# A five-stage perceiver block on eight cores: router, context output and distance attention in another order

## The chip, the cores and the metric

The kernel runs on the 8 cores of one Trainium2 chip, two dies of four cores. Each core holds all 128 rows of one of two batch elements and works out the whole chain for them, except in the last two stages, where it works for the 32 rows that it writes. No core talks to another. The metric is the device time in microseconds of the slowest core.

## The reference

Five layers stand one after another, each added to x of its normed input (2 x 128 rows, 512 columns). The two that come first, cross-attention over a context of 2048 x 384 and a gated scan, are not touched. Of the other three what matters is

```python
# router: the best half of the rows attend to each other, 16 heads of 32
gate = sigmoid(x @ Wg); _, idx = top_k(gate, C)
q, k, v = (attn_in @ W for W in (Wq, Wk, Wv))        # attn_in = x[idx]
o = (softmax(q k / sqrt(dh)) v) @ Wo
out[idx] = o * gate[idx]
# context attention, one head over 2048 keys
weights = softmax((x @ Wq + bq) (ctx @ Wk + bk));  out = weights (ctx @ Wv + bv)
# distance attention, 16 heads of 32, causal
dot = q k;  vals = |q|^2 + |k|^2
scores = dot * dot / (vals - 2.0 * dot + 1e-6) + mask
out = (softmax(scores) v) @ w_out + b_out
# then 16 experts of 128 hidden columns, weighed by sigmoid gates
```

## The kernel before

Everything is written out by hand: one instruction stream for each engine, with semaphores between them. The order in the text is the order on the engine. The residual x lies in `X`; each stage puts it with an identity product (`rows_into`) into two banks of the matmul memory (`ROW_BANKS`), half the columns each, adds its own product on top (`add_product`), and `moments`/`normed` (lines 839 to 847) take mean and variance from there and write the normed `XN`. Every TensorE product is made by a helper, `mm` (line 1227) or `turn` (line 1252, a transposition), and ScalarE's copies by `copy` (line 560), so these lines name many things; the tile names tell them apart. `stay_warm(count, bank)` is `count` identity products whose result nobody reads. In the trace a float32 product appears as two records, two for each weight load too; a transposition as one.

Router. VectorE compares each row's gate with all others (`rank_gt`, `rank_eq`, lines 1047 and 1049) and writes the 0/1 choice `f_sel` in two equal copies (line 1052). TensorE gathers the rows with it (`f_xt`), makes queries and keys in two halves of the columns (`chosen_queries_and_keys`), ScalarE takes each half out (`f_qk`), TensorE turns it (`turn_queries_and_keys`), and VectorE writes keys and masked queries (`f_kt`, `f_qm`, lines 1063 and 1064). Then `chosen_scores` by halves, VectorE's maximum and difference (1074, 1075), ScalarE's exponential `f_p`, TensorE's turn, a copy of each half into `f_pt` (VectorE the first at line 1098, ScalarE the second), and `weigh_chosen` with the values `f_v`. VectorE divides by the sums (1080, 1081, 1090) into `f_o`, TensorE turns both halves, ScalarE copies them to `f_ot`, and the product with `fw_o` gives `f_y`, which the last product scatters into the residual's banks.

Context attention. The 2048 keys are four chunks; each is weighed by `weigh_chunk` into a bank of its own and VectorE adds them up with their weights in `c_o` (`add_chunk`, line 1133, 384 columns). TensorE puts X into its two banks, turns the three 128-column slices of `c_o` into bank 5, ScalarE copies them to `c_ot` at once, and the product with `cw_v` follows.

Distance attention. `a_qm` holds -2q, masked by head, for the core's 32 rows. Bank 7 takes `a_qm` times the keys, that is -2 dot, and ScalarE squares it with scale -0.5 (`a_d2`, line 784). Bank 2 takes the denominator: the epsilon, |q|^2, again -2 dot, and |k|^2. ScalarE inverts it by Ln and Exp (lines 787, 788) into `a_inv`, in two pairs of tiles; VectorE multiplies, masks and takes the maximum (1179 to 1182); ScalarE's exponential (791) and VectorE's division (1185, 1186) give the probabilities `a_p`. VectorE then adds the bias to the values (`a_v`, 1189), TensorE turns all four tiles into bank 0, VectorE copies them to `a_pt` (1191), and four products weigh the values. Each engine then takes half the heads out (`a_ot`). Between these TensorE turns `e_sel_raw` for the expert stage.

The loads come from one queue on SyncE, which waits for counts of TensorE's and VectorE's semaphores (`rows_ps`, `x_done`, `cs_ps`, `co_ps`) and issues the weights of the stages behind. POOL subtracts the rounded context (`cx_lo`, line 538) from the point at which `f_gate` is there, and adds two biases to X.

## Time and profile before

| | |
|---|---|
| time, median of 3 runs | 262.57 us (262.38 to 262.67) |
| the profiled execution, time | 260.65 us |
| its span on the slowest core | 258.8 us (all cores 258.4 to 258.8) |
| granted TensorE clock, every core | 1.00 |
| busy: TensorE / its weight loads | 248.9 / 201.4 us |
| busy: VectorE / ScalarE / GpSimd | 130.5 / 114.3 / 24.9 us |

The span runs from the first to the last instruction of a core; the profiled execution's time also holds what lies around it. Busy times of pipelined products overlap, so a busy TensorE isn't one at its peak. In a timeline each line is a run of like instructions: when the first starts, how long from there to the last one's end, engine, line of the code, operation, the tile written, the tiles read, shapes, count, and in brackets how long the engine stood idle before and what released it.

### The profile page before, as it was taken

The page shows a single profiled execution, that of the slowest core. Times are in us where ns is not written, and L with a number is a line of the kernel's source. Part 1 is how long each engine was busy: PE and PEld are TensorE (multiplying, and loading weights), DVE is VectorE, ACT ScalarE, POOL GpSimd, SP SyncE. Part 2 cuts the span into 40 slices and gives each one's busy share as a digit, 9 for nine tenths or more (in the row PEclk, how much of TensorE's full clock was granted, in tenths as well). Part 3 has the DMA queues.
Part 4 walks back from the last instruction along what each step waited for, and adds up shares of the span by engine and source line. Part 5 has one row for each costly group of instructions (what it writes and reads, how often), then busy time and mean ns, then how long its engine had stood idle before and what let it go on. Part 6 is the DMA issues. An engine that isn't in the chain of part 4 may idle for free.

```text
span 258.8 us, 4375 instructions; the slowest of 8 cores (258.4 to 258.8 us)
## 1 busy us (share of the span) xinstructions
PE 248.9 (96%) x1769; PEld 201.4 (78%) x1769; DVE 130.5 (50%) x268; ACT 114.3 (44%) x260; POOL 24.9 (10%) x33
## 2 busy tenths in 40 slices
PE   7999999999999999999999999799999999999996
PEld 7878889888887888888878668766698898695662
DVE  0569264656065686767413693636303461527422
ACT  1177456256352777767624428722422420125210
POOL 1000700000000000000003100095320000100000
PEclk9999999999999999999999999999999999999999
DMA  5996300000000400497899970460069589999000
GB/s 126 292 312 127 129 0 4 1 0 0 3 0 6 156 3 0 95 313 245 190 294 265 260 272 22 93 193 0 3 139 329 152 272 270 272 286 339 21 0 13
DMA packets 24018, 35.57 MB, mean 137 GB/s; under 512 B 4192, under 2 KB 10416, under 8 KB 24000
## 3 DMA queue, kind: packets, MB, share of 16 engines
q1 hardware_dynamic: 23568, 34.52, 46.5%
q10 hardware_dynamic: 432, 0.79, 0.9%
q8 instruction: 14, 0.23, 0.3%
q14 instruction: 4, 0.03, 0.0%
HBM read 35.24 MB, written 0.07 MB: 136 GB/s over the span
## 4 chain that ended last, share of the span: by engine, by line
PE 87%; DVE 7%; ACT 3%; issue 1%; POOL 0%; DVEq 0%; POOLq 0%; ACTq 0%
PE PS L1227 73%; PE PS L1252 11%; PE PS L1808 3%; DVE bn L839 1%; DVE XN L847 1%; DVE negmax L891 0%; ACT rstd L570 0%; DVE f_o L1090 0%; DVE mv L841 0%; DVE xn_own L847 0%; ACT rstd L571 0%; ACT probs L607 0%; ACT c_p L757 0%; DVE gate_junk L1041 0%; DVE f_sum L1080 0%
## 5 line engine op out<-in xcount | busy, mean ns | idle before, releaser
L855 DVE TENSOR_TENSOR kst<-PS,kst 64x512 fp32r<-64x512 f32 x32 | 22.0, 689 | 23.4 <-ACT kst L560 22.8
L560 ACT ACTIVATE kst<-PS 64x512 fp32r<-64x512 f32 x32 | 19.0, 594 | 13.1 <-PE PS L1227 12.7
L607 ACT ACTIVATE probs<-PS,negmax 128x512 f32<-128x512 f32 x32 | 21.6, 687 | 4.7 <-DVE negmax L894 4.7
L1227 PE MATMUL PS<-ident 128*128 128x128 f32 x132 | 21.1, 312 | 1.6 <-POOL ident L498 1.6
L1227 PEld LDWEIGHTS PS<-ident 128*128 128x128 f32 x132 | 19.1, 221 | 3.4 <-issue 1.6
L891 DVE TENSOR_REDUCE negmax<-PS 128x1 f32<-128x1024 f32 x16 | 19.2, 1218 | 2.0 <-PE PS L1227 2.0
L1227 PE MATMUL PS<-wkv_hi,ct_hi 128*128 128x512 f32 x48 | 19.1, 397 | 0.0
L1227 PE MATMUL PS<-wkv_lo,ct_hi 128*128 128x512 f32 x48 | 18.7, 390 | 0.0
L1227 PE MATMUL PS<-wkv_hi,ct_lo 128*128 128x512 f32 x48 | 18.7, 390 | 0.0
L1227 PE MATMUL PS<-ct_hi,wkv_hi 128*128 128x512 f32 x48 | 18.0, 396 | 0.3 <-DVE wkv_lo L855 0.3
L1227 PE MATMUL PS<-ct_lo,wkv_hi 128*128 128x512 f32 x48 | 17.9, 394 | 0.0
L1252 PE MATMUL PS<-ident,probs 128*128 128x128 f32 x128 | 17.7, 272 | 0.0
L1227 PE MATMUL PS<-ct_hi,wkv_lo 128*128 128x512 f32 x48 | 17.7, 390 | 0.0
L1252 PEld LDWEIGHTS PS<-ident,probs 128*128 128x128 f32 x128 | 15.3, 140 | 3.1 <-ACT probs L607 0.2
L538 POOL TENSOR_TENSOR cx_lo<-cx,cx_hi 128x1536 fp32r<-128x1536 f32 x4 | 13.7, 3434 | 31.8 <-ACT cx_hi L560 31.8
L901 DVE COPY probs_t<-PS 128x512 f32<-128x512 f32 x16 | 10.9, 687 | 9.7 <-PE PS L1252 9.7
L1227 PE MATMUL PS<-probs_t,vx 128*64 128x128 f32 x256 | 15.7, 276 | 0.0
L560 ACT ACTIVATE vx<-PS 128x512 f32<-128x512 f32 x14 | 8.4, 601 | 15.7 <-PE PS L1227 15.7
L1227 PEld LDWEIGHTS PS<-probs_t,vx 128*64 128x64 f32 x256 | 13.8, 137 | 1.5 <-issue 1.5
L1227 PE MATMUL PS<-kst,q_hi 128*128 128x512 f32 x32 | 14.3, 447 | 0.4 <-ACT probs L607 0.4
L560 ACT ACTIVATE probs_t<-PS 128x512 f32<-128x512 f32 x16 | 9.5, 602 | 8.1 <-PE PS L1252 8.1
L1227 PE MATMUL PS<-kst,q_lo 128*128 128x512 f32 x32 | 12.6, 393 | 0.0
(307 smaller groups left out, 466.2 us busy)
## 6 DMA issues: line engine op xcount, KB each, us to landing
e_val<-in_L_ffn_values SPq DMA_DIRECT2D x4, 1024.0 KB, 13.6
cx<-in_ctx SPq DMA_DIRECT2D x1, 3072.0 KB, 20.4
ctx_in<-in_ctx SPq DMA_DIRECT2D x3, 768.0 KB, 7.4
wq_x<-in_L_xattn_Wq SPq DMA_DIRECT2D x1, 1024.0 KB, 12.6
wo_x<-in_L_xattn_Wo SPq DMA_DIRECT2D x1, 1024.0 KB, 6.5
gwv<-in_L_attn_Wv SPq DMA_DIRECT2D x1, 1024.0 KB, 8.2
gwg<-in_L_attn_Wg SPq DMA_DIRECT2D x1, 1024.0 KB, 14.0
gwo<-in_L_attn_Wo SPq DMA_DIRECT2D x1, 1024.0 KB, 15.0
```

Of the source, the lines that this page charges most:

```text
L538: pool.tensor_tensor(cx_lo[:, here, :], cx[:, here, :], cx_hi[:, here, :].bitcast(F32), ALU.subtract).then_inc(cxlo_done, 1)
L560: return act.activation(out_ap, in_ap, ACT.Copy, scale=scale)
L607: act.activation(probs[:, j, :], PS[:, j, :], ACT.Exp, bias=negmax[:, n:n + 1], accum_out=sums[:, n, j:j + 1]).then_inc(exp_done, 1)
L839: ins = dve.bn_stats(bn[0:rows, c, :], PS[0:rows, ROW_BANKS[i][c], 0:W])
L847: dve.tensor_scalar(xn[:, half], PS[0:rows, ROW_BANKS[i][c], 0:W], mv[0:rows, 0:1], rstd[0:rows, :], ALU.subtract, ALU.mult).then_inc(xn_r ...
L855: return dve.tensor_tensor(out_ap, full, high.bitcast(F32), ALU.subtract)
L891: ins = dve.tensor_reduce(negmax2[:, n, i:i + 1], PS[:, 2 * i:2 * i + 2, :], AX.XY, ALU.max, negate=True)
L901: dve.tensor_copy(probs_t[n % 3][:, j, :], PS[:, TURN_BANKS[(NCH * n + j) % len(TURN_BANKS)], :]).then_inc(pt_dve, 1)
L1227: return pe.matmul(bank_ap, lhsT, rhs, start=first, stop=last)
L1252: return pe.transpose(out_ap, in_ap, ident[0:n, 0:n])
L1808: ins = pe.matmul(PS[tile(g, OWN), bank, 0:width], lhsT(g, k), rhs(g, k), start=k == 0, stop=k == slices - 1)
```

## The change

Seven edits, all behind 163 us of the trace.
1. `f_sel` is written in one instruction of 128x128, its source broadcast, in place of two of 128x64.
2. TensorE makes the first half's scores ahead of the second half's turn; the value slices 0 and 1 come together behind that turn.
3. VectorE works out the first half's sum and reciprocal ahead of the copy of the turned probabilities, not behind it.
4. The output product is cut in two: first half turned, warm product, first half's products, second half turned, second half's products.
5. The last context chunk is added in three slices of 128 columns; each slice is turned into a bank of its own, copied by ScalarE and multiplied by itself, with the two halves of X put in between. One warm product goes.
6. The denominator's bank no longer takes -2 dot. VectorE copies the dot product out of bank 7 (`a_dot`), adds it to the denominator by pairs, and ScalarE squares the copy.
7. The probabilities of the distance attention are turned by pairs into banks 0 and 2. ScalarE copies the first pair, VectorE the second, and the weighing is done by pairs. The e_sel turns stand ahead, and VectorE's addition for `a_v` stands between the two divisions.

```diff
--- before.py
+++ after.py
@@ -55,6 +55,7 @@
 XT_BANKS = {1: (6, 4), 3: (0, 2), 4: (0, 7)}
 XT_COUNT = {1: 2, 3: 4, 4: 6}
 WEIGHED_BANKS = (4, 5)
+COT_BANKS = (5, 6, 0)
 CQ_BANKS = (4, 5, 6, 7)
 CQK_BANKS = (2, 0, 3)
 MH, MDH = 16, 32
@@ -264,6 +265,7 @@
         a_v = at("a_v", VREG + 8192, [P, D])
         a_inv, a_d2, a_p, a_pt = (
             at(n, PREG + 16384 + 2048 * i, [P, KD, P]) for i, n in enumerate(("a_inv", "a_d2", "a_p", "a_pt")))
+        a_dot = at("a_dot", PREG + 36864, [P, KD, P])
         x_own = at("x_own", PREG + 26624, [OWN, D])
         xn_own = at("xn_own", PREG + 28672, [OWN, D])
         a_qp = at("a_qp", VREG + 28672, [P, D])
...
@@ -378,12 +379,13 @@
         co_ps, co_done, cot_ps, cot_done = (sem(n) for n in ("co_ps", "co_done", "cot_ps", "cot_done"))
 
         a_ps = sem("a_ps")
-        AXT_PS, AQP_PS, AQ_PS, AK_PS, ADOT_PS, ADEN_PS, AV_PS, APT_PS, AO_PS, AOP0_PS, AOP1_PS = range(1, 12)
+        AXT_PS, AQP_PS, AQ_PS, AK_PS, ADOT_PS, ADEN_PS, AV_PS, APT0_PS, APT1_PS, AO_PS, AOP0_PS, AOP1_PS = range(1, 13)
         a_act = sem("a_act")
-        AQM2_DONE, AK2_DONE, AD2_DONE = range(1, 4)
+        AQM2_DONE, AK2_DONE, AD2_DONE, APT0_DONE = range(1, 5)
+        aden_done = sem("aden_done")
         aexp_done, aot_act, aot_dve = sem("aexp_done"), sem("aot_act"), sem("aot_dve")
         a_dve = sem("a_dve")
-        AXT_DONE, AQP_DONE, AQM_DONE, AK_DONE, AV_DONE, APT_DONE, AOP_DONE = range(1, 8)
+        AXT_DONE, AQP_DONE, AQM_DONE, AK_DONE, ADOT_DONE, AV_DONE, APT1_DONE, AOP_DONE = range(1, 9)
         ainv_done, amax_done, ap_done = (sem(n) for n in ("ainv_done", "amax_done", "ap_done"))
 
         e_ps = sem("e_ps")
@@ -770,8 +772,9 @@
             act.activation(c_weight[:, :], c_nb[:, :], ACT.Exp, scale=-1.0, bias=c_nb_least[:, 0:1]).then_inc(cweight_done, 1)
             take_chunk_hi(2)
             take_chunk_hi(3)
-            act.wait_ge(cot_ps, 1)
-            copy(c_ot[:, :, :], by_tile(5, KC)).then_inc(cot_done, 1)
+            for d in range(KC):
+                act.wait_ge(cot_ps, d + 1)
+                copy(c_ot[:, d, :], PS[:, COT_BANKS[d], 0:P]).then_inc(cot_done, 1)
 
 
             inverse_root(4)
@@ -780,16 +783,18 @@
             act.activation(a_qm2[:, :, :, :], a_qm[:, :, :, :], ACT.Square).then_inc(a_act, 1)
             act.wait_ge(a_dve, AK_DONE)
             act.activation(a_k2[:, :, :], a_kt[:, :, :], ACT.Square).then_inc(a_act, 1)
-            act.wait_ge(a_ps, ADOT_PS)
-            act.activation(a_d2[:, :, :], by_tile(7, KD), ACT.Square, scale=-0.5).then_inc(a_act, 1)
-            act.wait_ge(a_ps, ADEN_PS)
-            for pair in PAIRS_OF_TILES:
-                link(act.activation(a_inv[:, pair, :], by_tile(2, KD)[:, pair, :], ACT.Ln))
+            act.wait_ge(a_dve, ADOT_DONE)
+            act.activation(a_d2[:, :, :], a_dot[:, :, :], ACT.Square, scale=-0.5).then_inc(a_act, 1)
+            for i, pair in enumerate(PAIRS_OF_TILES):
+                act.wait_ge(aden_done, i + 1)
+                link(act.activation(a_inv[:, pair, :], a_inv[:, pair, :], ACT.Ln))
                 act.activation(a_inv[:, pair, :], a_inv[:, pair, :], ACT.Exp, scale=-1.0).then_inc(ainv_done, 1)
             for m in range(KD):
                 act.wait_ge(amax_done, m // 2 + 1)
                 act.activation(a_p[:, m, :], a_p[:, m, :], ACT.Exp, bias=a_nmax[:, m:m + 1],
                                accum_out=a_sum[:, m:m + 1]).then_inc(aexp_done, 1)
+            act.wait_ge(a_ps, APT0_PS)
+            copy(a_pt[:, 0:2, :], by_tile(0, 2)).then_inc(a_act, 1)
             act.wait_ge(esel_in, 16)
             act.wait_ge(e_ps, ESELT_PS)
             copy(e_selt[:, :, :], by_tile(6, KD, EXP_N)).then_inc(e_act, 1)
@@ -1048,11 +1053,9 @@
                               accum_out=rank_gt[:, 0:1])
             link(dve.scalar_tensor_tensor(f_junk[:, 1, :], PS[:, 0, 0:P], gsel[:, 0:1], below[:, :],
                                           ALU.is_equal, ALU.mult, accum_out=rank_eq[:, 0:1]))
-            for i in range(2):
-                dve.tensor_scalar(f_sel[:, i, :], iota_key[:, 0:CAP], rank_gt[:, 0:1], rank_eq[:, 0:1], ALU.subtract,
-                                  ALU.is_equal).then_inc(sel_done, 1)
-
-            dve.wait_ge(sel_done, 2)
+            dve.tensor_scalar(f_sel[:, :, :], iota_key[:, 0:CAP].unsqueeze(1).to_broadcast([P, 2, CAP]), rank_gt[:, 0:1],
+                              rank_eq[:, 0:1], ALU.subtract, ALU.is_equal).then_inc(sel_done, 1)
+            dve.wait_ge(sel_done, 1)
             dve.tensor_scalar(f_gate[:, :, :], f_sel[:, :, :], gsel[:, 0:1], None, ALU.mult).then_inc(f_dve, 1)
             dve.wait_ge(f_ps, FXT1_PS)
             dve.tensor_copy(f_xt[:, 2:4, :, :], by_pair_of_copies(2)).then_inc(f_dve, 1)
@@ -1094,10 +1097,11 @@
 
             shifted(0, 7)
             shifted(1, 3)
+            dve.wait_ge(fexp_done, 1)
+            sum_inverse(0)
             dve.wait_ge(ft_ps, 1)
             dve.tensor_copy(f_pt[:, 0:2, :], by_tile(0, 2)).then_inc(fpt_dve, 1)
             dve.wait_ge(fexp_done, 2)
-            sum_inverse(0)
             sum_inverse(1)
             scaled_values(0, 4)
             scaled_values(1, 0)
@@ -1151,7 +1155,10 @@
             link(add_chunk(1))
             take_chunk_lo(3)
             link(add_chunk(2))
-            add_chunk(3).then_inc(co_done, 1)
+            dve.wait_ge(co_ps, NCH)
+            for d in range(KC):
+                dve.scalar_tensor_tensor(c_o[:, tile_cols(d)], PS[:, 4 + NCH - 1, tile_cols(d)], c_weight[:, NCH - 1:NCH],
+                                         c_o[:, tile_cols(d)], ALU.mult, ALU.add).then_inc(co_done, 1)
 
 
             moments(4)
@@ -1174,6 +1181,13 @@
                               ALU.add).then_inc(a_dve, 1)
 
 
+            dve.wait_ge(a_ps, ADOT_PS)
+            dve.tensor_copy(a_dot[:, :, :], by_tile(7, KD)).then_inc(a_dve, 1)
+            dve.wait_ge(a_dve, ADOT_DONE)
+            dve.wait_ge(a_ps, ADEN_PS)
+            for pair in PAIRS_OF_TILES:
+                dve.tensor_tensor(a_inv[:, pair, :], by_tile(2, KD)[:, pair, :], a_dot[:, pair, :], ALU.add
+                                  ).then_inc(aden_done, 1)
             for i, pair in enumerate(PAIRS_OF_TILES):
                 dve.wait_ge(ainv_done, i + 1)
                 link(dve.tensor_tensor(a_p[:, pair, :], a_d2[:, pair, :], a_inv[:, pair, :], ALU.mult))
@@ -1185,10 +1199,11 @@
                 link(dve.reciprocal(a_rinv[:, pair], a_sum[:, pair]))
                 dve.tensor_tensor(a_p[:, pair, :], a_p[:, pair, :], a_rinv[:, pair].unsqueeze(2).to_broadcast([P, 2, P]),
                                   ALU.mult).then_inc(ap_done, 1)
-            dve.wait_ge(a_ps, AV_PS)
-            dve.tensor_tensor(a_v[:, :], PS[:, 5, :], a_bv[:, :], ALU.add).then_inc(a_dve, 1)
-            dve.wait_ge(a_ps, APT_PS)
-            dve.tensor_copy(a_pt[:, :, :], by_tile(0, KD)).then_inc(a_dve, 1)
+                if i == 0:
+                    dve.wait_ge(a_ps, AV_PS)
+                    dve.tensor_tensor(a_v[:, :], PS[:, 5, :], a_bv[:, :], ALU.add).then_inc(a_dve, 1)
+            dve.wait_ge(a_ps, APT1_PS)
+            dve.tensor_copy(a_pt[:, 2:4, :], by_tile(2, 2)).then_inc(a_dve, 1)
             dve.wait_ge(a_ps, AO_PS)
             for j in range(HPT // 2, HPT):
                 here = slice(MDH * j, MDH * (j + 1))
@@ -1528,7 +1543,7 @@
             pe.wait_ge(gsel_done, 1)
             turn(PS[:, 0, 0:P], gsel[:, 0:1].to_broadcast([P, P])).then_inc(grow_ps, 1)
             stay_warm(4, 7)
-            pe.wait_ge(sel_done, 2)
+            pe.wait_ge(sel_done, 1)
             for half, bank in ((0, 5), (1, 2)):
                 pe.wait_ge(xn_ready, 4 + half)
                 if half:
@@ -1597,10 +1612,9 @@
             chosen_queries_and_keys(1, 0, range(2))
             turn_queries_and_keys(0, 5)
             chosen_queries_and_keys(1, 0, range(2, KD)).then_inc(f_ps, 1)
-            chosen_values((0,))
+            chosen_scores(0, 7)
             turn_queries_and_keys(1, 2)
-            chosen_scores(0, 7)
-            chosen_values((1,))
+            chosen_values((0, 1))
             pe.wait_ge(f_act, FSELT_DONE)
             chosen_scores(1, 3)
             chosen_values((2, 3)).then_inc(f_ps, 1)
@@ -1614,14 +1628,19 @@
             weigh_chosen(1, 0)
             rows_into(3, (1,))
             turn_chosen_output(0, 7)
-            turn_chosen_output(1, 2)
             stay_warm(1, 5)
             pe.wait_ge(fwo_in, 16)
-            for k in range(KD):
-                pe.wait_ge(fot_done, k // 2 + 1)
-                for c in range(2):
-                    ins = mm(PS[tile(c, CAP), 4, 0:W], f_ot[:, k, :], fw_o[:, k, HALVES[c]], k == 0, k == KD - 1)
-            ins.then_inc(fy_ps, 1)
+
+            def chosen_output_product(half):
+                pe.wait_ge(fot_done, half + 1)
+                for k in (2 * half, 2 * half + 1):
+                    for c in range(2):
+                        ins = mm(PS[tile(c, CAP), 4, 0:W], f_ot[:, k, :], fw_o[:, k, HALVES[c]], k == 0, k == KD - 1)
+                return ins
+
+            chosen_output_product(0)
+            turn_chosen_output(1, 2)
+            chosen_output_product(1).then_inc(fy_ps, 1)
             rows_into(3, (0,))
             pe.wait_ge(fy_done, 1)
             for c in range(2):
@@ -1704,15 +1723,23 @@
             weigh_chunk(2)
             weigh_chunk(3)
             pe.wait_ge(bias_added, 2)
-            rows_into(4)
-            pe.wait_ge(co_done, 1)
-            for d in range(KC):
-                ins = turn(PS[:, 5, tile(d)], c_o[:, tile(d)])
-            ins.then_inc(cot_ps, 1)
-            stay_warm(1, 4)
+            def turn_context_output(d):
+                pe.wait_ge(co_done, d + 1)
+                turn(PS[:, COT_BANKS[d], 0:P], c_o[:, tile(d)]).then_inc(cot_ps, 1)
+
+            def add_context_output(d):
+                pe.wait_ge(cot_done, d + 1)
+                add_product(4, lambda d: c_ot[:, d, :], cw_v, (d,), KC - 1)
+
+            rows_into(4, (0,))
+            turn_context_output(0)
+            rows_into(4, (1,))
+            turn_context_output(1)
             pe.wait_ge(cwv_in, 16)
-            pe.wait_ge(cot_done, 1)
-            add_product(4, lambda d: c_ot[:, d, :], cw_v, range(KC), KC - 1)
+            add_context_output(0)
+            turn_context_output(2)
+            add_context_output(1)
+            add_context_output(2)
 
 
 
@@ -1754,8 +1781,6 @@
             for m in range(KD):
                 ins = mm(PS[:, 7, tile(m)], query(a_qm, m), a_kt[:, m, :], True, True)
             ins.then_inc(a_ps, 1)
-            for m in range(KD):
-                mm(PS[:, 2, tile(m)], query(a_qm, m), a_kt[:, m, :], False, False)
             pe.wait_ge(a_act, AK2_DONE)
             mm(PS[:, 2, :], by_head, flat(a_k2[:, :, :]), False, True).then_inc(a_ps, 1)
 
@@ -1765,19 +1790,30 @@
             for c, half in enumerate(HALVES):
                 mm(PS[0:OWN, ROW_BANKS[5][c], 0:W], pick[:, :], X[:, half], True, False)
             pe.wait_ge(esel_in, 16)
-            stay_warm(2, 1)
-            for m in range(KD):
-                pe.wait_ge(ap_done, m // 2 + 1)
-                ins = turn(PS[:, 0, tile(m)], a_p[:, m, :])
-            ins.then_inc(a_ps, 1)
             for k in range(KD):
                 ins = turn(PS[:, 6, tile(k, EXP_N)], e_sel_raw[:, tile(k)])
             ins.then_inc(e_ps, 1)
-            stay_warm(2, 3)
-            pe.wait_ge(a_dve, APT_DONE)
-            for m in range(KD):
-                ins = mm(PS[:, 1, tile(m)], a_v[:, tile(m)], a_pt[:, m, :], True, True)
-            ins.then_inc(a_ps, 1)
+
+            def turn_own_probs(half, bank):
+                pe.wait_ge(ap_done, half + 1)
+                for m in range(2):
+                    ins = turn(PS[:, bank, tile(m)], a_p[:, 2 * half + m, :])
+                ins.then_inc(a_ps, 1)
+
+            def weigh_own(half):
+                for m in (2 * half, 2 * half + 1):
+                    ins = mm(PS[:, 1, tile(m)], a_v[:, tile(m)], a_pt[:, m, :], True, True)
+                return ins
+
+            turn_own_probs(0, 0)
+            stay_warm(2, 1)
+            pe.wait_ge(a_dve, AV_DONE)
+            pe.wait_ge(a_act, APT0_DONE)
+            weigh_own(0)
+            turn_own_probs(1, 2)
+            stay_warm(1, 3)
+            pe.wait_ge(a_dve, APT1_DONE)
+            weigh_own(1).then_inc(a_ps, 1)
             pe.wait_ge(awo_in, 16)
             stay_warm(3, 3)
             pe.wait_ge(aot_act, HPT // 2)
```

## Rows read from the trace of the kernel before

**Rows 1.** The page's part 2: granted clock of TensorE in 40 slices.
```profile
PEclk9999999999999999999999999999999999999999
```

**Rows 2.** Timeline, router's choice: start, us, engine, line, operation, out<-in, count [idle before].
```profile
166.86 0.54 DVE L1052 TENSOR_SCALAR f_sel<-iota_key,rank_gt,rank_eq 128x64 f32<-128x64 f32 x2
167.43 0.29 DVE L1056 TENSOR_SCALAR f_gate<-f_sel,gsel 128x128 f32<-128x128 f32 x1
...
167.45 1.16 PE L1227 MATMUL PS<-f_sel,XN 128*128 128x128 f32 x8 [0.50 <-DVE f_sel L1052]
```

**Rows 3.** Timeline, the router's scores around the second turn.
```profile
173.40 0.44 PE L1252 MATMUL PS<-ident,f_qk 128*128 128x128 f32 x2
...
173.68 1.00 PE L1227 MATMUL PS<-f_kt,f_qm 128*128 128x64 f32 x8
...
174.09 0.68 DVE L1064 TENSOR_TENSOR f_qm<-PS,head_scale 128x512 f32<-128x512 f32 x1
...
175.19 1.10 PE L1227 MATMUL PS<-f_kt,f_qm 128*128 128x64 f32 x8
```

**Rows 4.** Timeline, router's sums, weighed values and output.
```profile
177.72 0.42 DVE L1098 COPY f_pt<-PS 128x256 f32<-128x256 f32 x1 [0.50 <-PE PS L1252]
...
179.35 0.70 PE L1227 MATMUL PS<-X,ident 128*128 128x256 f32 x2
179.38 1.21 DVE L1090 TENSOR_TENSOR f_o<-PS,f_rinv 64x128 f32<-64x128 f32 x4
...
180.03 0.33 PE L1252 MATMUL PS<-ident,f_o 64*128 64x64 f32 x2
180.40 0.28 ACT L560 ACTIVATE f_ot<-PS 128x128 f32<-128x128 f32 x1 [1.82 <-PE PS L1252]
...
181.33 1.95 PE L1227 MATMUL PS<-fw_o,f_ot 128*64 128x256 f32 x16
...
183.33 0.38 ACT L560 ACTIVATE f_y<-PS 128x256 f32<-128x256 f32 x1 [2.03 <-PE PS L1227]
```

**Rows 5.** Timeline, the end of the context attention.
```profile
214.99 1.03 PE L1227 MATMUL PS<-X,ident 128*128 128x256 f32 x4
215.26 0.62 DVE L1133 SCALAR_TENSOR_TENSOR c_o<-PS,c_weight,c_o 128x384 f32<-128x384 f32 x1 [1.53 <-PE PS L1227]
...
215.93 0.55 PE L1252 MATMUL PS<-ident,c_o 128*128 128x128 f32 x3
...
216.51 0.49 ACT L560 ACTIVATE c_ot<-PS 128x384 f32<-128x384 f32 x1 [4.89 <-PE PS L1252]
...
217.15 2.83 PE L1227 MATMUL PS<-cw_v,c_ot 128*128 128x256 f32 x12 [0.45 <-ACT c_ot L560]
...
220.01 0.43 DVE L839 BATCH_NORM_STATS2 bn<-PS 128x6 f32<-128x256 f32 x1 [0.86 <-PE PS L1227]
```

**Rows 6.** Timeline, the distance attention from dot product to weighed values.
```profile
230.27 1.95 PE L1227 MATMUL PS<-a_kt,a_qm 128*128 128x128 f32 x16
231.36 0.60 ACT L784 ACTIVATE a_d<-PS 128x512 f32<-128x512 f32 x1 [0.67 <-PE PS L1227]
...
233.12 0.38 ACT L787 ACTIVATE a_inv<-PS 128x256 f32<-128x256 f32 x1 [1.16 <-PE PS L1227]
...
236.44 1.05 PE L1227 MATMUL PS<-X,pick 128*32 128x256 f32 x4
...
236.67 0.42 DVE L1186 TENSOR_TENSOR a_p<-a_p,a_rinv 128x256 f32<-128x256 f32 x1
...
237.71 0.42 DVE L1186 TENSOR_TENSOR a_p<-a_p,a_rinv 128x256 f32<-128x256 f32 x1
...
238.06 0.68 DVE L1189 TENSOR_TENSOR a_v<-PS,a_bv 128x512 f32<-128x512 f32 x1
...
239.46 1.12 PE L1227 MATMUL PS<-a_pt,a_v 128*128 128x128 f32 x8
...
240.61 0.56 ACT L560 ACTIVATE a_ot<-PS 32x128 f32<-32x128 f32 x2 [1.31 <-PE PS L1227]
```

More of the change, by code:

```diff
@@ L352, in perceiver_program @@
             sem(n) for n in ("kdec_done", "qmask_done", "gzero", "gs_ps", "gpt_done", "go_ps"))
-        gsig_done, gsq_done, guo_done, gvar_ps, grs_done, gy_done = (
-            sem(n) for n in ("gsig_done", "gsq_done", "guo_done", "gvar_ps", "grs_done", "gy_done"))
-        z_done, ez_done, gsel_done, grow_ps, sel_done = (
-            sem(n) for n in ("z_done", "ez_done", "gsel_done", "grow_ps", "sel_done"))
+        gsig_done, gsq_done, gvar_ps, grs_done, gy_done = (
+            sem(n) for n in ("gsig_done", "gsq_done", "gvar_ps", "grs_done", "gy_done"))
+        z_done, gsel_done, grow_ps, sel_done = (sem(n) for n in ("z_done", "gsel_done", "grow_ps", "sel_done"))
         f_ps = sem("f_ps")
```

## The prediction

> **What bounds the kernel now.** I read the page first: TensorE works in nearly every slice and its granted clock is 0.9 or more, written 9, in all forty [rows 1]; the clocks by core say 1.000 for each. Then the chain of waits from 163 us on, because every edit lies behind that point. It stays on TensorE through the large products and leaves it in short relays: TensorE makes something, VectorE or ScalarE takes it out of its bank, TensorE goes on. So an edit is worth what it takes out of a relay, or out of TensorE's own queue, and nothing where the other of the two is late next. Then the timeline of the three stretches touched: the router [rows 2 to 4], the end of the context attention [rows 5], the distance attention [rows 6]. The profiled execution took 260.65 us with a span of 258.8; the median of the runs is 262.57. The 1.9 us between them lie outside what the change touches, so I work out the difference in the trace and take it off the median.
>
> Some durations serve throughout. A VectorE operation on 128x128 took 0.29 and on 128x256 0.42 us [rows 2, 4], so 128 columns more cost 0.13. From the start of two transposes to their reader it was 0.37 (64 columns each [rows 4]), and 0.48 in the f_qk and a_p places (half a f_kt copy ahead of f_qm in [rows 3]). A product of 128x256 columns is two records 0.215 apart: sixteen records in column pairs took 1.72, and 0.28 later ScalarE could read (181.33 to 183.33 [rows 4]). Where one wait precedes the next TensorE instruction it starts 0.05 after the release (215.88 to 215.93); where two stand in a row, 0.14 (217.00 to 217.15) [rows 5]. That last reading is mine: both bounds, 0.05 and 0.14, stay.
>
> **Router, choice of rows.** Two 128x64 instructions become one of 128x128 [rows 2]. The pair ends at 167.40 and TensorE starts at 167.45, so it is on the path. One takes 0.31 by its line in the trace and the pair 0.54 because they overlap; one with 64 columns more is 0.31 + 0.07 = 0.38. It ends at 167.24: **-0.16**. Bounds 0.1 and 0.25 (if it took f_gate's 0.29). The Trainium skill (VectorE: DVE Perf Modes, "The perf-mode tier table") gives such fp32 tensor_scalar on SBUF twice the rate. By that the wide one would be 0.35 and the gain 0.19; f_gate's 0.29 for 128 columns, beside 0.42 for 256 out of PSUM, looks like the single rate [rows 2, 4].
>
> **Router, scores ahead of the second turn.** The first scores go before the second turn and the first value slice behind it. Before, that slice covered ScalarE's copy of the second half; now the scores do. They hold TensorE 0.93 us (eight records, 1.00 with their tail [rows 3]), the slice with its wait 0.52, so the turn moves by 0.41 from 173.40 to 173.81. Its follower, the masked queries, ended 1.37 after the turn's start (174.09 + 0.68 - 173.40 [rows 3]), so now at 175.18; TensorE has by then turned (0.28, 173.40 to 173.68), done two slices (0.86) and changed shape between full and half columns (about 0.1 before and after), which ends at 175.2. The second scores start at 175.23, against 175.19 [rows 3]: **+0.04**, bounds -0.1 and +0.15.
>
> **Router, sums.** The first sum and reciprocal (0.66 together) leave the place between f_pt and f_o for an earlier one. The copy of f_pt comes 0.1 later, f_o some 0.3 earlier (179.1 instead of 179.38), since its own product must come first. But TensorE works on X until 179.35 + 0.43 = 179.78 and can turn at 179.87, not 180.03 [rows 4]: 0.16 of the 0.3 arrive.
>
> **Router, output order.** Before: both turns, a warm product, eight column pairs from 181.33, f_y at 183.33 [rows 4]. Now: turn at 179.87, ScalarE at 180.24 for 0.28, four pairs from 180.66 (two waits), second turn at 181.65, ScalarE 182.02 to 182.30, four pairs from 182.35, f_y at 182.35 + 0.86 + 0.28 = 183.49. The second turn used to be hidden behind nothing but the warm product; now its whole relay of 0.70 stands between the two halves. The two last edits with the 0.16 together: **+0.16**, bounds 0 and +0.3. DMA, POOL: fw_o's wait is moved, not added; POOL's first subtraction follows f_gate and starts 0.16 earlier, with nothing waiting. The router comes to 0.0.
>
> **Context output by slices.** The last weighted addition, 0.62 for 384 columns, becomes three of 0.35 (0.62 less 0.27) that start some 0.28 apart: first slice ready at 215.61, the last at 216.17 instead of 215.88 [rows 5]. TensorE puts half of X in (0.43 from 214.99), turns slice 0 at 215.66, puts the other half in to 216.23 and turns slice 1. ScalarE gets slice 0 at 216.06 for 0.28, and the first product starts at 216.35 + 0.14 = 216.49. From there TensorE isn't let down: 0.86, turn of slice 2 (0.13), 0.86, 0.86, which ends at 219.20, and the second moments start 0.28 later, at 219.48. Before, 220.01 [rows 5]: **-0.53**. Before, X lay under the addition, then turns, a ScalarE copy of 0.49 and the warm product stood alone; what is left of that is one slice's relay. Bounds: -0.3 (a further 0.1 at each of the two later waits) and -0.7 (one wait only, slices 0.29 each). It needs VectorE and ScalarE free: both waited for this chain. What is late next is the norm's relay, which has the same four warm products in its shadow.
>
> **Distances.** Eight of the sixteen records from 230.27, at 0.112 each, go [rows 6]: the denominator's last product comes 0.90 earlier. In its place VectorE copies the dot product (0.69 for 512 columns, from 231.36) and adds it in two of 0.42. The sum is ready at 232.22 + 0.42 = 232.64, ScalarE's square of the copy ends at 232.7, so the first Ln starts at 232.74 instead of 233.12 [rows 6]: 0.38 of 0.90. The square now waits for VectorE, and behind it in ScalarE's queue stands only that Ln. The value product on TensorE also comes 0.90 earlier. The gain alone would be -0.38, and it is not additive:
>
> **Probabilities in two banks.** The first pair is normed at 237.09 - 0.38 = 236.71. TensorE ends the X product at 236.52 and the four e_sel turns at 236.87, turns the first pair then, ScalarE has it from 237.35 to 237.73, and the first two weighings run 237.87 to 238.33 (two waits). VectorE meanwhile adds a_v (0.68, moved ahead of the second norm): that norm ends at 237.92 instead of 237.75, hidden, because the second turn waits for TensorE until 238.33. VectorE copies at 238.81 for 0.42, the last weighings start at 239.28 and the readers 0.75 later (240.61 - 239.41 less four records of 0.112), at 240.03. Before 240.61 [rows 6]: **-0.58** for both edits together. Bounds: -0.3, if the first copy or the weighing is 0.3 later, and -0.95, if the second turn follows its norm at 237.97. So most of what the distances give is eaten here: what is late is the first half's relay, with its e_sel turns ahead.
>
> The loads of the end stage have landed: by the page's DMA part they take 13.6 us, and by the timeline the last e_val issue ends at 228 us and is read from 251 us on; neither their issue nor that of aw_o moves by more than 0.2 us. The sum is 0.0 - 0.53 - 0.58 = -1.1: 259.5 for the profiled execution, **261.45** for the median.
>
> **The rivals.**
> Full overlap. Each relay costs one wait, the second turn follows its norm, and the router keeps its 0.16: -0.16 - 0.7 - 0.95 = -1.8, 260.8 us. For it: all VectorE and ScalarE work here has idle time before it. Against: the weighing ahead of the turn is in TensorE's own order.
> Relays eaten. Each new hand-over costs 0.1 to 0.2 more than read here (there are two more in the router's output, two in the context, two in the attention), or the bounds' poor ends meet: +0.3 - 0.3 - 0.3 = -0.3, 262.3 us. This holds too if what the diff announces doesn't come about, that is if VectorE's slices or ScalarE's half copies end no earlier than the whole did. For it: the 0.14 readings. Against: the parts are shorter than the whole in every row.
> Slower: the clock. The change takes the warm product out of the context's relay. If the granted clock then fell from 2.4 to 1.2 GHz over the context's last product, its 2.83 us would take as much again less the latency, some 2.6 us [rows 5]: 261.45 + 2.6 = 264.1. It decides from the first slice of the clock row that isn't 9. Against: the clock held through the 0.5 us ahead of f_sel's product and the 0.45 ahead of cw_v's [rows 1, 2, 5], and the new gaps are shorter. The Trainium skill (TensorE: Matmul & The Clock Gate, "HAM oscillation — how this bites in real kernels") warns that an idle TensorE is throttled again. [...]
>
> **How the numbers follow.** Forecast (-1.5 to -0.7: 261.05 to 261.9) 0.62; full overlap 0.13; relays eaten 0.19, a third of it beyond 262.1; the clock 0.03; 0.03 for what I don't see. The range from 260.7 to 262.1 leaves out the best end of the full overlap, the worst of the relays, and the clock. The measurement can tell 0.2% (0.53 us) from no change. Faster by more, under 262.04: 0.81; within: 0.14; slower: 0.05.
>
> **What would show it.** One f_sel record of about 0.38; the second scores within 0.1 of where they stood against f_sel's product; f_y no earlier against the first f_ot turn than 3.3 us; the second bn of the context 0.5 sooner after the last weighing; first Ln 0.4 sooner after a_kt; the second a_p turn starting at the end of the first weighings, not of the norm; 9 in the clock row throughout. I am wrong if a new wait over 0.3 us shows on TensorE, if the second turn follows its norm directly, or if anything before 163 us moves.

## The result, and the profile after

The changed kernel takes 261.42 us in the median (261.22 to 262.48, 5 runs) against 262.57 before (262.14 to 263.72, 5 runs); the ratio is 0.9953, 95% interval 0.9938 to 0.9969. The prediction had 261.45 for this median, and 259.5 for the profiled execution, which took 261.22. The total fits better than its parts do, so the parts come first.

The page of the slowest core after, core 1 (span 259.5 us; cores 257.2 to 259.5), has one row that answers to [rows 1] with something new, the granted clock:

```profile
PEclk9999999999999999999999988999999999999999
```

In stretches of 2 us (busy time and count by engine, then clock, then share and rate of the DMA engines) core 1 shows where:

```profile
148.00:150.00 2.00, 2.00 (x19) 1.77 (x18) 2.00 (x5) 0.16 (x1) 0.00 (x0) 1.00 1.01 312
150.00:152.00 2.00, 2.00 (x8) 0.74 (x6) 1.93 (x5) 1.30 (x4) 0.00 (x0) 0.82 0.80 303
...
162.00:164.00 2.00, 2.00 (x10) 1.68 (x9) 0.33 (x2) 2.00 (x2) 0.00 (x0) 0.81 0.03 8
164.00:166.00 2.00, 2.00 (x15) 1.88 (x14) 1.31 (x4) 0.54 (x3) 0.00 (x0) 0.89 0.00 0
166.00:168.00 2.00, 1.21 (x11) 1.02 (x10) 1.54 (x5) 1.53 (x7) 0.00 (x0) 1.00 0.60 111
```

It is 0.81, between the two levels of 1.2 and 2.4 GHz, for about 15 us (150 to 165), in code that the change doesn't touch, with TensorE busy 2.00 of 2.00 us before it fell. Cores 0 to 3 had it for as long, cores 4 to 7 for under 4 us, and the mean clocks (0.978 to 0.989 on cores 0 to 3) show it in all five executions of the changed kernel. What it costs can be read: from the first product with the context (`PS<-ct_hi,wkv_hi`) to gate_junk it is 155.0 to 155.1 us on every core before, 157.0 to 157.2 after on cores 0 to 3 and 155.6 to 155.7 on 4 to 7. So the slowest core after carries 2.0 us that are not the change's.

Before, the profiled execution had the clock at 1.00 and took 260.65 us, and the other five took 262.14 to 263.72. Their clocks are not on record. That they are longer by 1.5 to 3.1 us would fit the same low clock, and is not shown to be it.

So I compare stages, from marker to marker within a trace, on cores with the full clock throughout the stage: before on cores 0, 1, 4 and 5, after on 4 to 7. The stages of one kernel stay within 0.03 us of their mean over such cores. The moment at which a core reaches the router differs by 0.4 to 1.4 us between the cores of an execution, mostly because the first context load ends at another time (the 155 us behind it are the same on every core before). On the later chips some executions, of the kernel before too, ran with a lower clock on some cores; the times below are of the others, and where one profile has such cores (context_only, cores 2 and 3), its stages are read on the other six.

| stage, us | before | after | step |
|---|---|---|---|
| choice: start of gate_junk to the product with f_sel | 3.38 | 3.19 | -0.19 |
| f_sel's product to ScalarE's f_y | 15.88 | 16.28 | +0.40 |
| router as a whole: gate_junk to first bn behind f_y | 20.51 | 20.72 | +0.21 |
| first bn behind f_y to the last weighted addition | 30.69 | 30.69 | 0 |
| last weighted addition to the second bn | 4.75 | 4.17 | -0.58 |
| second bn to a_kt | 9.33 | 9.32 | 0 |
| a_kt to the first a_ot | 11.27 | 10.72 | -0.55 |
| a_ot to the last addition for the output | 15.89 | 15.88 | 0 |

The three steps add up to -0.92 us. The router after, core 5, by TensorE's timeline (it answers to [rows 3, 4]; columns as there):

```profile
173.01 0.39 PE L1267 MATMUL PS<-ident,f_qk 128*128 128x128 f32 x2
173.33 1.08 PE L1242 MATMUL PS<-fw_v,f_xt 128*64 128x256 f32 x8
174.47 1.08 PE L1242 MATMUL PS<-f_kt,f_qm 128*128 128x64 f32 x8
...
178.65 0.70 PE L1242 MATMUL PS<-X,ident 128*128 128x256 f32 x2
179.28 0.33 PE L1267 MATMUL PS<-ident,f_o 64*128 64x64 f32 x2
179.54 0.49 PE L1242 MATMUL PS<-ident 128*128 128x128 f32 x2
180.07 1.08 PE L1242 MATMUL PS<-fw_o,f_ot 128*64 128x256 f32 x8
181.08 0.33 PE L1267 MATMUL PS<-ident,f_o 64*128 64x64 f32 x2
181.78 1.08 PE L1242 MATMUL PS<-fw_o,f_ot 128*64 128x256 f32 x8 [0.37 <-ACT f_ot L562]
```

Before, on core 5 as well, TensorE had to wait for the second half of f_o with its second turn, and the product came behind both:

```profile
180.65 0.33 PE L1252 MATMUL PS<-ident,f_o 64*128 64x64 f32 x2 [0.29 <-DVE f_o L1090]
```

After, between the two halves of the output product lie 0.70 us from the second turn to its reader, 0.37 of them idle. From the second scores to the first f_ot turn it is 179.28 - 174.47 = 4.81 us, and it was 4.84 before (175.19 to 180.03 [rows 3, 4]): the earlier sums haven't moved that turn. VectorE's timeline, and two lines of ScalarE's that are wanted below:

```profile
166.23 0.34 DVE L1056 TENSOR_SCALAR f_sel<-iota_key,rank_gt,rank_eq 128x128 f32<-128x128 f32 x1
...
178.38 1.21 DVE L1093 TENSOR_TENSOR f_o<-PS,f_rinv 64x128 f32<-64x128 f32 x4 [0.38 <-PE PS L1242]
```
```profile
179.65 0.28 ACT L562 ACTIVATE f_ot<-PS 128x128 f32<-128x128 f32 x1 [1.82 <-PE PS L1267]
181.45 0.28 ACT L562 ACTIVATE f_ot<-PS 128x128 f32<-128x128 f32 x1 [1.53 <-PE PS L1267]
```

f_o starts 3.91 behind the second scores instead of 4.19 [rows 3, 4], and now waits for TensorE. Its first half ends at about 178.98 (half of the 1.21), but TensorE is at the X product until 179.28. The f_sel instruction took 0.34.

The context after, core 5, TensorE and then ScalarE, answering to [rows 5]:

```profile
214.58 0.59 PE L1242 MATMUL PS<-X,ident 128*128 128x256 f32 x2
215.25 0.33 PE L1267 MATMUL PS<-ident,c_o 128*128 128x128 f32 x1
215.42 0.60 PE L1242 MATMUL PS<-X,ident 128*128 128x256 f32 x2
215.85 0.27 PE L1267 MATMUL PS<-ident,c_o 128*128 128x128 f32 x1
216.04 1.10 PE L1242 MATMUL PS<-cw_v,c_ot 128*128 128x256 f32 x4
216.98 0.27 PE L1267 MATMUL PS<-ident,c_o 128*128 128x128 f32 x1
217.09 1.89 PE L1242 MATMUL PS<-cw_v,c_ot 128*128 128x256 f32 x8
```
```profile
215.62 0.28 ACT L562 ACTIVATE c_ot<-PS 128x128 f32<-128x128 f32 x1 [4.41 <-PE PS L1267]
216.16 0.28 ACT L562 ACTIVATE c_ot<-PS 128x128 f32<-128x128 f32 x1 [0.27 <-PE PS L1267]
217.29 0.28 ACT L562 ACTIVATE c_ot<-PS 128x128 f32<-128x128 f32 x1 [0.85 <-PE PS L1267]
```

Only the first slice's relay is open; the other two copies lie under products, and no later product waits. The first product starts 0.14 behind ScalarE's end (215.90).

The distance attention, same core, TensorE and VectorE, answering to [rows 6]:

```profile
229.28 1.06 PE L1242 MATMUL PS<-a_kt,a_qm 128*128 128x128 f32 x8
...
235.89 0.44 PE L1267 MATMUL PS<-ident,a_p 128*128 128x128 f32 x2
236.16 0.61 PE L1242 MATMUL PS<-ident 128*128 128x128 f32 x4
236.89 0.68 PE L1242 MATMUL PS<-a_pt,a_v 128*128 128x128 f32 x4
237.41 0.38 PE L1267 MATMUL PS<-ident,a_p 128*128 128x128 f32 x2
237.63 0.39 PE L1242 MATMUL PS<-ident 128*128 128x128 f32 x2
238.31 0.71 PE L1242 MATMUL PS<-a_pt,a_v 128*128 128x128 f32 x4 [0.29 <-DVE a_pt L1206]
```
```profile
235.35 0.42 DVE L1200 TENSOR_TENSOR a_p<-a_p,a_rinv 128x256 f32<-128x256 f32 x1
...
236.48 0.42 DVE L1200 TENSOR_TENSOR a_p<-a_p,a_rinv 128x256 f32<-128x256 f32 x1
237.83 0.42 DVE L1206 COPY a_pt<-PS 128x256 f32<-128x256 f32 x1 [0.92 <-PE PS L1267]
```

The second norm (VectorE's division, L1200) ends at 236.90, its turn starts at 237.41, behind the first weighings.

### The profile page after: what moved, and what is told of

The parts are those of the page before. It is cut to its first block, busy times and chain, and to the rows that moved or that the text cites. A ratio compares the mean times of both kernels' runs of the same rounds, so it can differ in the third digit from the quotient of the medians.

```text
span 259.5 us, 4361 instructions; the slowest of 8 cores (257.2 to 259.5 us)
## 1 busy us (share of the span) xinstructions
PE 249.9 (96%) x1757; PEld 201.4 (78%) x1757; DVE 131.6 (51%) x272; ACT 114.9 (44%) x263; POOL 24.9 (10%) x33
## 4 chain that ended last, share of the span: by engine, by line
PE 88%; DVE 6%; ACT 2%; issue 1%; POOL 0%; DVEq 0%; POOLq 0%; ACTq 0%
PE PS L1242 74%; PE PS L1267 11%; PE PS L1844 3%; DVE bn L844 1%; DVE XN L852 1%; DVE negmax L896 0%; ACT rstd L572 0%; DVE mv L846 0%; DVE xn_own L852 0%; ACT rstd L573 0%; ACT probs L609 0%; ACT c_p L759 0%; DVE gate_junk L1046 0%; DVE c_pt_lo L860 0%; DVE gprob_t L1020 0%
## 5 line engine op out<-in xcount | busy, mean ns | idle before, releaser
L1242 PE MATMUL PS<-ident 128*128 128x128 f32 x128 | 20.0, 308 | 1.6 <-POOL ident L500 1.6
L1242 PEld LDWEIGHTS PS<-ident 128*128 128x128 f32 x128 | 18.3, 220 | 3.0 <-POOL ident L500 1.6
```

Of the source, the lines that this page charges most:

```text
L1242: return pe.matmul(bank_ap, lhsT, rhs, start=first, stop=last)
```

## The experiments

They ran on three chips: the three parts alone and best1 on one (kernel before 260.43 to 260.59 us), the dot product alone, the two banks alone and the two router orders on a second (260.54, one time), the last three on a third (259.99 to 260.61, median 260.50). Whether one of these is the chip of the first measurement, here called the first chip, is not on record. A diff shows the core of an edit. It is against the kernel before for the parts that are called alone, except the router's, and against the changed kernel for all others.

**The three parts alone.** Router alone, that is the changed kernel with the context and attention edits undone (the diff is against the changed kernel):

```diff
-                if i == 0:
-                    dve.wait_ge(a_ps, AV_PS)
-                    dve.tensor_tensor(a_v[:, :], PS[:, 5, :], a_bv[:, :], ALU.add).then_inc(a_dve, 1)
...
+            for m in range(KD):
+                mm(PS[:, 2, tile(m)], query(a_qm, m), a_kt[:, m, :], False, False)
```

> The four router edits alone, context and distance attention as before. The trace of the changed kernel had its router stage (second bn in front of it to first bn behind it) at 21.43 us against 21.22 before, the choice 0.20 shorter and all behind it 0.40 longer. If the terms are independent of the rest: 21.4 us again, time +0.1 to +0.3 us against before. The prediction on record had 0.0. A theory by which the router is worth its halves (full overlap) has the stage at 21.05.

Measured: choice 3.19, router 20.72 us, every other stage as before. Times 260.66 to 260.87, ratio 1.0009 (0.9993 to 1.0025). The router's edits together lose 0.2 us: as its stage said, at the edge of what a time can show.

Context alone, edit 5:

```diff
-            add_chunk(3).then_inc(co_done, 1)
+            for d in range(KC):
+                dve.scalar_tensor_tensor(c_o[:, tile_cols(d)], PS[:, 4 + NCH - 1, tile_cols(d)], c_weight[:, NCH - 1:NCH],
+                                         c_o[:, tile_cols(d)], ALU.mult, ALU.add).then_inc(co_done, 1)
```

> The context output by slices alone. From the last weighted addition's start to the second bn behind the product it was 4.75 us before and 4.17 in the changed kernel. Expected here 4.17 too, time -0.6 us. If the gain of the whole came from elsewhere (the start of the kernel, the clock), this interval moves by less than 0.2.

Measured: 4.17, nothing else moved. One time, 259.61, is 0.9 less than before; with one time and starts that differ by up to 1.4 us it says little. The interval is the evidence: -0.58.

Attention alone, edits 6 and 7:

```diff
-            for m in range(KD):
-                mm(PS[:, 2, tile(m)], query(a_qm, m), a_kt[:, m, :], False, False)
...
+            turn_own_probs(0, 0)
+            stay_warm(2, 1)
+            pe.wait_ge(a_dve, AV_DONE)
+            pe.wait_ge(a_act, APT0_DONE)
+            weigh_own(0)
+            turn_own_probs(1, 2)
```

> Both edits of the distance attention alone. From a_kt's start to the first a_ot it was 11.27 us before and 10.72 in the changed kernel. Expected 10.72, time -0.55 us.

Measured: a_kt to a_ot 10.71 us, times 259.97 and 260.04, 0.5 below before. So the three parts are independent: +0.21, -0.58, -0.56 alone and +0.21, -0.58, -0.55 together.

**Is the gain of the attention that of its two edits?** The dot product once, alone:

```diff
+            dve.wait_ge(a_ps, ADOT_PS)
+            dve.tensor_copy(a_dot[:, :, :], by_tile(7, KD)).then_inc(a_dve, 1)
...
+                dve.tensor_tensor(a_inv[:, pair, :], by_tile(2, KD)[:, pair, :], a_dot[:, pair, :], ALU.add
+                                  ).then_inc(aden_done, 1)
```

> The dot product once, alone; the probabilities turned in one bank as before. The first Ln came 3.42 us after a_kt instead of 3.78 with the change. Theory, VectorE's chain is late here and TensorE is not: the 0.36 reach the end, a_kt to a_ot 11.27 - 0.36 = 10.91 us. Rival, the chain is closed by TensorE's value product: 10.4 or less (0.9 gone with the four products).

Measured: first Ln 3.41, a_kt to a_ot 10.93; -0.34 us. VectorE's chain is late, TensorE's isn't. Time 260.13 against 260.54, one each.

The two banks alone:

```diff
+                if i == 0:
+                    dve.wait_ge(a_ps, AV_PS)
+                    dve.tensor_tensor(a_v[:, :], PS[:, 5, :], a_bv[:, :], ALU.add).then_inc(a_dve, 1)
+            dve.wait_ge(a_ps, APT1_PS)
+            dve.tensor_copy(a_pt[:, 2:4, :], by_tile(2, 2)).then_inc(a_dve, 1)
```

> The two banks alone; the dot product twice as before. In the changed kernel the first turn started when TensorE was done with X and e_sel, and a_ot came 3.17 us later. Without the 0.90 that the dot product gives TensorE, that turn starts at 237.42 + 0.35 = 237.77 on the clock of the trace of before, and a_ot at 240.94 instead of 240.61: a_kt to a_ot 11.60 us, slower than before by 0.3. The rival, gains that simply add (0.55 of which the dot product has 0.36), has 11.08.

Measured: 11.60 us, 0.33 slower than before; time 260.72 against 260.54, one each. TensorE's timeline, core 4, shows the order that closes the chain, and VectorE's the norms that have been there for long:

```profile
235.62 1.05 PE L1232 MATMUL PS<-X,pick 128*32 128x256 f32 x4
236.60 0.41 PE L1257 MATMUL PS<-ident,e_sel_raw 16*128 16x16 f32 x4
236.94 0.44 PE L1257 MATMUL PS<-ident,a_p 128*128 128x128 f32 x2
237.21 0.61 PE L1232 MATMUL PS<-ident 128*128 128x128 f32 x4
237.94 0.68 PE L1232 MATMUL PS<-a_pt,a_v 128*128 128x128 f32 x4
238.46 0.38 PE L1257 MATMUL PS<-ident,a_p 128*128 128x128 f32 x2
```
```profile
235.84 0.42 DVE L1190 TENSOR_TENSOR a_p<-a_p,a_rinv 128x256 f32<-128x256 f32 x1
...
236.97 0.43 DVE L1190 TENSOR_TENSOR a_p<-a_p,a_rinv 128x256 f32<-128x256 f32 x1
```

The first norm ends at 236.26, its turn starts 0.68 later. In the changed kernel it starts about 0.1 later (235.77 and 235.89 above), because the four products saved let TensorE come sooner. The two edits are worth -0.34 and +0.33 alone and -0.56 together: here the halves paid only where TensorE was there as soon as the first half was.

**What does the router lose by?** The changed kernel with the output order as before:

```diff
             turn_chosen_output(0, 7)
+            turn_chosen_output(1, 2)
             stay_warm(1, 5)
...
             chosen_output_product(0)
-            turn_chosen_output(1, 2)
             chosen_output_product(1).then_inc(fy_ps, 1)
```

> The changed kernel with the router's output product in its old order. Router stage (gate_junk to the first bn behind f_y) 20.72 us in the changed kernel, 20.51 before, 20.06 with scores and output both in the old order. Theory: the output order costs 0.57 and the scores order the rest, so 20.15 here. Rival, what costs is the scores order: 20.6.

Measured: router 20.13 us, 0.59 less than changed. Time 258.67.

And with the scores order as before:

```diff
-            chosen_scores(0, 7)
+            chosen_values((0,))
             turn_queries_and_keys(1, 2)
-            chosen_values((0, 1))
+            chosen_scores(0, 7)
+            chosen_values((1,))
```

> The changed kernel with the scores behind the second turn as before. Same theory: the scores order costs 0.1, router stage 20.62 us. Rival: 20.2. If the two costs overlap, this kernel and the one without the output order leave out more or less than 0.66 together.

Measured: 20.67, 0.05 less. Time 259.30. The costs add within 0.02: 0.59 + 0.05, and 0.66 with both undone (best1, below). On top of the sums the output order costs 0.59, more than the choice and the sums bring together (0.45).

**A version that beats both.** The changed kernel with both router orders undone, and the second turn of the probabilities ahead of the first weighings:

```diff
             turn_own_probs(0, 0)
             stay_warm(2, 1)
+            turn_own_probs(1, 2)
             pe.wait_ge(a_dve, AV_DONE)
             pe.wait_ge(a_act, APT0_DONE)
             weigh_own(0)
-            turn_own_probs(1, 2)
-            stay_warm(1, 3)
             pe.wait_ge(a_dve, APT1_DONE)
```

> The changed kernel with the old order of the router's scores and of its output, and with the second turn of the probabilities put ahead of the first weighings (its warm product taken out). Theory, what is late in the attention is the second turn standing behind the first weighings: it then follows its norm, a_kt to a_ot 10.72 - 0.45 = 10.3 us; the router comes to 21.0 us (21.22 - 0.20). Together 0.9 us less than the changed kernel, 1.8 less than before. Rival: the first copy by ScalarE is what is late, then the attention stays at 10.6 to 10.7.

Measured: router 20.06, context 4.17, a_kt to a_ot 10.32 us; one time, 258.49, 2.0 below before. For the router -0.20 was expected and -0.45 came. TensorE, core 5:

```profile
235.02 0.44 PE L1267 MATMUL PS<-ident,a_p 128*128 128x128 f32 x2
235.29 0.61 PE L1242 MATMUL PS<-ident 128*128 128x128 f32 x4
236.10 0.44 PE L1267 MATMUL PS<-ident,a_p 128*128 128x128 f32 x2 [0.19 <-DVE a_p L1200]
236.37 1.39 PE L1242 MATMUL PS<-a_pt,a_v 128*128 128x128 f32 x8
```

The second turn follows its norm, with 0.19 of idle time, and 0.40 us are gone: what was late in the changed kernel was the turn behind the weighings.

Of the router's 0.45, 0.19 are the choice, and 0.25 lie between f_sel's product and f_y (15.63 against 15.88). Only the sums are left there. With the old output order the first turn comes no earlier either, but the second half of f_o ends 0.25 earlier against the second scores than before (5.15 instead of 5.40 us), and the second turn follows the first with hardly any idle time:

```profile
179.00 0.70 PE L1267 MATMUL PS<-ident,f_o 64*128 64x64 f32 x4
```

**The double wait.** Best1 with one satisfied wait moved:

```diff
+            pe.wait_ge(cwv_in, 16)
             rows_into(4, (0,))
...
-            pe.wait_ge(cwv_in, 16)
             add_context_output(0)
```

> The kernel called best1 with one wait moved: TensorE's wait for the weights cw_v (long satisfied) stands ahead of the first half of X instead of directly ahead of the first product of a slice. Theory, two waits in a row cost 0.14 against 0.05 for one: the first product starts 0.05 behind ScalarE's first c_ot copy, and the last addition's start to the second bn is 4.17 - 0.09 = 4.08 us. Rival, the 0.14 belongs to a product behind a transposition: 4.17 stays. Time against before: router -0.45, context -0.58 or -0.67, attention -0.95, in all -2.0 us (ratio 0.992).

Measured: 4.11, and the product starts 0.07 behind the copy (core 4):

```profile
215.83 0.27 PE L1267 MATMUL PS<-ident,c_o 128*128 128x128 f32 x1
215.94 1.12 PE L1242 MATMUL PS<-cw_v,c_ot 128*128 128x256 f32 x4
```
```profile
215.59 0.28 ACT L562 ACTIVATE c_ot<-PS 128x128 f32<-128x128 f32 x1 [4.41 <-PE PS L1267]
```

The 0.07 is not the price of one wait: the product stands 0.11 behind the turn in TensorE's own queue, as it does where nothing is waited for (216.98 and 217.09 in the context after), and so couldn't start sooner. That is the 0.03 by which 4.08 was missed. What the waits cost shows where TensorE is idle. In the router after, the first product of f_ot has two waits in its text (fw_o's and f_ot's) and starts at 180.07, 0.14 behind the copy's end at 179.93; the second has one and starts at 181.78, 0.05 behind 181.73. That second product stands behind a transposition too, so the rival is out. Time 258.48 (258.45 to 258.59, 5 runs) against 260.50, ratio 0.9927 (0.9915 to 0.9940). Of all versions its stages are the shortest; best1, at one time of 258.49, is too near to tell by the whole.

**The clock, and the whole once more.** The changed kernel without any edit:

> The changed kernel once more, on the chip of the other experiments. The stages say +0.21 (router), -0.58 (context), -0.55 (attention): -0.92 us against before, ratio 0.9965. Rival: the granted clock of 0.81 for some 4 to 14 us from 150 us on, seen in its first profile, belongs to the change: then it shows here too, and the ratio is above 0.998. If it belongs to the chip or the moment, the clock is 1.00.

Measured: clock 1.000 on all eight cores, stages as in the first profile, 259.47 us (259.24 to 259.76, 5 runs) against 260.50, ratio 0.9965 (0.9952 to 0.9979). The stages' -0.92 is 0.9965 too. This is not, as written, the chip of the other experiments, but a third one. The low clock of the first chip doesn't follow from the change alone. Nor does it need the change's router or attention: context_only has it on another chip, on cores 2 and 3, with 1.00 on the other six. The page of its core 3 (span 270.6 us):

```profile
PEclk9999999999999999999999888888888888888888
```

Each digit stands for 6.8 us, so it falls in the slice that starts at 149 us, the same place, ahead of every edit, and stays down to the end.

The warm product of the context put back:

```diff
+            stay_warm(1, 4)
             pe.wait_ge(cwv_in, 16)
             add_context_output(0)
```

> The changed kernel with the context's warm product put back ahead of the first slice's product. Theory: the clock does not need it, the clock row is unchanged, and its 0.22 of TensorE lies on the path: last addition to second bn 4.17 + 0.15 to 0.25 us. Rival: it is hidden in the wait for ScalarE (4.17), or keeps a clock that else fell.

Measured: clock 1.000, last addition to second bn 4.24 instead of 4.17, time 259.52. My 0.15 to 0.25 was too much: the warm product lies mostly in the wait for ScalarE. The clock doesn't need it here.

## Why the prediction came out

**The total.** -1.1 us was said; the stages give -0.92, the medians -1.15 on the first chip and -1.03 on the third, both with intervals that hold -0.92. That 261.42 stands beside 261.45 is luck for a good part. The router came out at +0.21 and not at the 0.0 that was said (its three terms add up to +0.04). And the prediction put the 1.9 us between the median and the profiled execution outside what the change touches and carried them over. After, they were not between the two: the profiled execution took 261.22, not 259.5, and the clock's 2.0 us are in it. Without them it would be at about 259.3 (an estimate from the stage ahead of the router), beside 259.47 for the same kernel at full clock. The range and the direction rest on the two larger terms, and these were read rightly.

**The signs.** "9 in the clock row throughout" did not hold, and the stretch ahead of 163 us moved, by which the prediction called itself wrong; it is the clock of the first chip (gate_junk on the third at 162.6 to 163.9 us, 163.6 to 164.1 before). A new wait over 0.3 us on TensorE was another such sign, and the router has one of 0.37. The prediction's own relay of 0.70 has that wait in it, so the sign contradicted its sum.

**Choice: right.** -0.16 said, -0.19 measured, one instruction of 0.34 where 0.38 was said. The Trainium skill's double rate for such an instruction (VectorE: DVE Perf Modes, "The perf-mode tier table") gave 0.35 and -0.19, and the trace has 0.34 and -0.19. The trace decides for that reading of f_sel, though f_gate still takes the 0.29 by which I chose otherwise, so it doesn't show that the rate is doubled in general.

**Scores: right.** +0.04 said, +0.05 to +0.07 measured by undoing it; the second scores stand 7.84 us behind f_sel's product instead of 7.74.

**Sums and output order: the step that failed.** Said: "0.16 of the 0.3 arrive", and the two edits together +0.16, bounds 0 and +0.3. Measured: none of it arrives at the first turn. TensorE starts that turn 0.63 us behind the start of the X product (178.65 to 179.28), where I had 0.52. The two edits come to +0.34 (no_scores_order: 16.22 against 15.88), just outside the bound. More telling is what I didn't split. The sums with the old output order are worth -0.25, because they reach the second turn and not the first: it waited 0.29 for f_o. The output order on top of them costs 0.59. I traced only the pair, and so missed that the one thing the sums could give stands where the new order has no use for it. What the output order costs without the sums was not run; as the first turn stands in the same place with and without them, about +0.3 is my estimate. The relay itself was read rightly, 0.70 between the halves.

**Context: right.** -0.53 said, -0.58 measured, and alone the same. The first slice's relay is what is left open, its 0.14 is there, and the later ones are hidden. The slices start 0.26 to 0.27 apart where 0.28 was said.

**Distances: right.** -0.38 for the first Ln said, -0.36 measured, and 0.34 of it reach a_ot when nothing else is changed.

**Banks: right in mechanism and size.** -0.58 for both said, -0.55 measured; the second turn starts behind the weighings, as said, not behind its norm. The steps on the way fit as well: first turn 7.54 us behind a_kt (7.53 by the prediction's times), first weighing 8.55 (8.53), a_ot 10.71 (10.69). The sentence "most of what the distances give is eaten" was the wrong way to put it. Without the distances the banks lose 0.33; it is the 0.90 us of TensorE time that they free which makes the halves pay.

**The rivals.** Full overlap failed at the places named against it, but best1 shows that its attention (-0.95) was to be had by another order of a few lines. Relays eaten: true of the router alone. The clock: it did fall on the first chip, from 150 us on, ahead of every edit and not where I had set the rival. Over the context it stayed at 1.00, with the warm product and without it, so the product was not needed for it here. That the Trainium skill (TensorE: Matmul & The Clock Gate, "HAM oscillation — how this bites in real kernels") has an idle TensorE throttled would ask for idle time ahead of a fall, and for a fall to 1.2 GHz; here the rows have TensorE busy throughout in the 2 us before it, and the clock at 0.81.

## What to carry to other kernels

Cutting a relay into parts paid where the later hand-overs lay under the first part's work (the context), and lost where the cut made work that had stood behind both hand-overs wait between them (the router's output, 0.59 of a relay of 0.70 us): write down what lies under each hand-over before and after. Put a transposition whose input is ready ahead of products that don't hurry, and a satisfied wait ahead of the work that stands before the instruction which will really wait. Cost each edit of a bundle alone and with its neighbours: here -0.34 and +0.33 alone made -0.56 together, and an edit worth -0.25 hid in a pair that lost 0.34.

## What the runs showed of the hardware

Two waits directly ahead of a TensorE product cost 0.14 us from the release to its start, though one of them was satisfied before; one cost 0.05 (the products at 180.07 and 181.78 in the router after; those at 236.89 and 238.31 in the attention after likewise). The granted clock stood at 0.81 for about 15 us on cores 0 to 3 of the first chip, with TensorE busy 2.00 of 2.00 us ahead of the fall, and this cost 2.0 us; it stood at 0.81 from about 150 us to the end on cores 2 and 3 of another chip, and at 1.00 in the same code in other executions. I don't know what sets it. Stages between markers repeat within 0.03 us of their mean over cores, kernels and four measurements, while whole times of the kernel before differ by up to 2 us (262.57 in the median, 260.65 with the profile, 260.50 later).
